# The last tile's down product of an AdaLN block, taken block by block into four banks of 128 tokens

## The edit

For the last tile of the last chunk alone, the seven-product scheme is replaced by the plain eight block products (96 matmuls of 128 by 256 in all; before, 84). The 512 tokens are split in four groups of 128, each with a bank of its own (4, 5, 7 and 0) that holds all 512 output columns. First all of half 0 of the hidden units goes into the four banks, then all of half 1. A bank's result is added to `xs` in one operation and its 256 KB output is issued by itself. A fourth block of z and of the weights (high and low part) is made, and the sums of z for this tile are not made. The tile is written out behind a loop that is one round shorter.

```diff
--- before.py
+++ after.py
@@ -31,6 +31,7 @@
 UNITS = 6
 GU = 4
 PRE_SLOT = 5
+LAST_BANKS = (4, 5, 7, 0)
 BLK = 7
 EPS = 1e-5
 
@@ -211,6 +212,7 @@
         zs_done, zs_hi, zs_lo = (sem(n) for n in ("zs_done", "zs_hi", "zs_lo"))
         d_p1, d_p5, d_q, d_c11, d_v, d_a0, d_c12, d_c21 = (
             sem(n) for n in ("d_p1", "d_p5", "d_q", "d_c11", "d_v", "d_a0", "d_c12", "d_c21"))
+        d_last, x_last = sem("d_last"), sem("x_last")
         dq_copied, dv_copied, dv_saved = (sem(n) for n in ("dq_copied", "dv_copied", "dv_saved"))
         x_c11, x_w, x_v, x_c12, x_c21 = (sem(n) for n in ("x_c11", "x_w", "x_v", "x_c12", "x_c21"))
         wf_done, ws_done, whi_done, wlo_done = (sem(n) for n in ("wf_done", "ws_done", "whi_done", "wlo_done"))
@@ -291,6 +293,19 @@
 
             return [(src, z_blocks(a, s_, blk, blk + 1).rearrange("p (q h u) -> p h q u", q=2, h=2))
                     for blk, src in ((Z11, z32[0][0]), (Z12, z32[1][0]), (Z22, z32[1][1]))]
+
+        def last_weights(a, s_):
+
+            tile = (ffw[1][:, DN_AT:DN_AT + 4096], hc[:, :, :, :].rearrange("p c j n -> p (c j n)").bitcast(F16))[a]
+            return tile[:, 2 * DN_ELEMS + s_ * HD2:2 * DN_ELEMS + (s_ + 1) * HD2]
+
+        def last_z(a, s_):
+
+            return z16[a][:, 2 * BLK * 2 * P + s_ * 2 * P:2 * BLK * 2 * P + (s_ + 1) * 2 * P]
+
+        def last_z_pieces(a, s_):
+
+            return z_pieces(a, s_) + [(z32[0][1], last_z(a, s_).rearrange("p (q h u) -> p h q u", q=2, h=2))]
 
         def pre_part(w, part):
 
@@ -379,7 +394,9 @@
                     load_unit(c, i)
             ov = out.rearrange("(n p) d -> n p d", p=P)
             for n in range(NCH):
-                if n % GC == 0:
+                if n >= NCH - GC:
+                    sp.wait_ge(x_last, n - (NCH - GC) + 1)
+                elif n % GC == 0:
                     for done in (x_c11, x_w, x_v, x_c12, x_c21):
                         sp.wait_ge(done, NT * (NF - 1) + n // GC + 1)
                 sp.dma_start(ov[n], xs[:, n * D:(n + 1) * D]).then_inc(out_done, 16)
@@ -482,6 +499,8 @@
                     for b0, b1 in (((0, 4),), ((4, 5), (5, 7)))[part]:
                         hi, lo = (dn_blocks(par, i - GU, s_, b0, b1) for s_ in range(2))
                         ins = TT(lo, down_f32(wf, b0, b1), hi, ALU.subtract)
+                    if isinstance(c, int) and c == NF - 1 and part == 0:
+                        ins = TT(last_weights(i - GU, 1), wf[:, 0:HD2], last_weights(i - GU, 0), ALU.subtract)
                     ins.then_inc(wlo_done, 1)
 
             def slot(n):
@@ -668,6 +687,8 @@
                     ins = nc.scalar.copy(unit_part(par, i, part, 0), unit_f32(wf, part))
                 else:
                     b0, b1 = ((0, 4), (4, 7))[part]
+                    if isinstance(c, int) and c == NF - 1 and part == 0:
+                        nc.scalar.copy(last_weights(i - GU, 0), wf[:, 0:HD2])
                     ins = nc.scalar.copy(dn_blocks(par, i - GU, 0, b0, b1), down_f32(wf, b0, b1))
                 ins.then_inc(whi_done, 1)
 
@@ -733,10 +754,10 @@
 
                 return v.rearrange("p (h n) -> p h n", h=2)
 
-            def z_hi(s, a):
+            def z_hi(s, a, pieces=z_pieces):
 
                 act.wait_ge(z_done, s * 2 + 2)
-                for src, dst in z_pieces(a, 0):
+                for src, dst in pieces(a, 0):
                     ins = nc.scalar.copy(dst, src)
                 ins.then_inc(zhi_done, 1)
 
@@ -784,11 +805,12 @@
                 act.wait_ge(m7_mm, s + 1)
                 nc.scalar.copy(V_sb, B[2]).then_inc(V_saved, 1)
 
-            def gelu(s, earlier=True):
+            def gelu(s, earlier=True, sums=True):
 
                 act.wait_ge(W_added, s + 1)
                 if earlier:
                     act.wait_ge(zlo_done, s)
+                if earlier and sums:
                     act.wait_ge(zs_done, s)
                 nc.scalar.activation(halves(T[0]), gate_of[0], ACT.Gelu_apprx_tanh, scale=1.0 / W_SCALE).then_inc(th_done, 1)
                 act.wait_ge(m4_mm, s + 1)
@@ -800,6 +822,8 @@
                 for j in range(0, QUADS, 2):
                     s, t = c * QUADS + j, c * NT + j // 2
                     start = first and j == 0
+                    end = last and j == QUADS - 2
+                    pieces = last_z_pieces if end else z_pieces
                     unit = None
                     if j == 2 and not first:
                         unit = (c, UNITS - 1, par)
@@ -836,21 +860,22 @@
                     q_out(s + 1)
                     if not start:
                         act.wait_ge(d_a0, t)
-                    z_hi(s, 0)
+                    z_hi(s, 0, pieces)
                     w_save(s + 1)
                     v_out2(s + 1)
                     if start:
                         modulate2(NCH - 1)
-                    zs_hi_out(s, 0)
+                    if not end:
+                        zs_hi_out(s, 0)
                     if not start:
                         act.wait_ge(x_v, t)
                     v_save(s + 1)
-                    gelu(s + 1)
+                    gelu(s + 1, sums=not end)
                     if start:
                         hi2(NCH - 1)
                     else:
                         act.wait_ge(d_c21, t)
-                    z_hi(s + 1, 1)
+                    z_hi(s + 1, 1, pieces)
                     if start:
                         act.wait_ge(lt_done[1], NCH)
                         act.wait_ge(wo_mm, NCH)
@@ -862,10 +887,6 @@
                 chunk(cp * 2 + 1, 1)
                 chunk(cp * 2 + 2, 0)
             chunk(NF - 1, 1, last=True)
-            zs_hi_out(NF * QUADS - 1, 1)
-            down_q(NF * NT - 1)
-            down_v(NF * NT - 1)
-            down_save(NF * NT - 1)
 
 
         @block.vector
@@ -1174,10 +1195,10 @@
 
                 return v.rearrange("p (h n) -> p h n", h=2)
 
-            def z_lo(s, a):
+            def z_lo(s, a, pieces=z_pieces):
 
                 dve.wait_ge(zhi_done, s + 1)
-                for (src, lo), (_, hi) in zip(z_pieces(a, 1), z_pieces(a, 0)):
+                for (src, lo), (_, hi) in zip(pieces(a, 1), pieces(a, 0)):
                     ins = V.tensor_tensor(lo, src, hi, ALU.subtract)
                 ins.then_inc(zlo_done, 1)
 
@@ -1266,20 +1288,24 @@
                         residual(NCH - 1)
                         k = links[0] - base
                         ln2_normalise(NCH - 1)
-                    k += z_sums(s, base, k, not start)
+                    if not end:
+                        k += z_sums(s, base, k, not start)
                     if not start:
                         x_add_rest(t - 1, (row - 1) % NT)
-                    z_lo(s, 0)
+                    z_lo(s, 0, last_z_pieces if end else z_pieces)
                     if start:
                         lo2(NCH - 2)
                     if j == 0 and not first:
                         k += unit(c, UNITS - 1, base, k)
                     elif j in (2, 4) and not last:
                         k += unit(c + 1, j // 2, base, k)
+                    if end:
+                        x_add_w(t - 1, (row - 1) % NT)
                     z_out(s + 1)
-                    zs_lo_out(s, 0)
-                    k += z_sums(s + 1, base, k)
-                    if not start:
+                    if not end:
+                        zs_lo_out(s, 0)
+                        k += z_sums(s + 1, base, k)
+                    if not start and not end:
                         x_add_w(t - 1, (row - 1) % NT)
                 return k
 
@@ -1291,12 +1317,13 @@
                 assert chunk(cp * 2 + 2, cp * (2 * per) + (base + per)) == per
             chunk(NF - 1, (NF - 2) * per + base, last=True)
             s, t = NF * QUADS - 1, NF * NT - 1
-            z_lo(s, 1)
-            zs_lo_out(s, 1)
             x_add_c21(t - 1, NT - 2)
-            x_add_rest(t, NT - 1)
-            x_add_w(t, NT - 1)
-            x_add_c21(t, NT - 1)
+            z_lo(s, 1, last_z_pieces)
+            for i in range(GC):
+                dve.wait_ge(d_last, i + 1)
+                rows = xrow(NCH - GC + i)
+                V.scalar_tensor_tensor(rows, B[LAST_BANKS[i]], 1.0 / (W_SCALE * MLP_SCALE), rows, ALU.mult,
+                                       ALU.add).then_inc(x_last, 1)
 
 
         @block.tensor
@@ -1606,7 +1633,30 @@
                 else:
                     down_begin(j // 2, 0, 0)
 
-            def chunk(c, par):
+            def last_down(t, par):
+
+                down(6, par, 1, Z22, DT4).then_inc(d_c21, 1)
+                for a in range(2):
+                    pe.wait_ge(zlo_done, t * 2 + (a + 1))
+                    for i, bank in enumerate(LAST_BANKS):
+                        half, q = divmod(i, 2)
+                        if a == 0:
+                            pe.wait_ge((x_c11, x_c12, x_w, z_done)[i], (t, t, t, t * 4 + 4)[i])
```

(26 more changed lines are left out.)

## The computation

```python
# x: (1, 2048, 512); gate and up weights (4096, 512), down weights (512, 4096), as 4-bit codes with scales
x = x + ga * attention(layernorm(x) * (1 + ca) + sa)        # linear attention, 16 heads
h = layernorm(x) * (1 + cb) + sb
gate = einsum("th,nh->tn", h, Wg)
up = einsum("th,nh->tn", h, Wu)
inter = gelu_tanh(gate) * up
x = x + gb * einsum("tn,hn->th", inter, Wd)                 # the down product
```

## Where the time went without the edit

| what | value |
|---|---|
| time, median of 3 (lowest to highest) | 1187.91 us (1185.73 to 1189.05) |
| the profiled execution: time, span | 1191.55 us, 1189.7 us |
| PE busy | 1150.7 us (97%) |
| DVE, ACT, POOL busy | 80%, 53%, 35% |
| chain that ended last | PE 88%, DVE 8%, ACT 2% |
| mean granted TensorE clock | 0.99 |

### Its profile

The page is one execution under the profiler, slowest core; times in us unless marked ns, Lnnn a source line. Parts: engine busy times, 40 slices in busy tenths (PEclk is TensorE's granted clock), DMA queues, the critical chain, the costliest instruction groups (busy, mean ns, idle before and its releaser), DMA issues.

```text
span 1189.7 us, 29414 instructions
## 1 busy us (share of the span) xinstructions
PE 1150.7 (97%) x11792; PEld 978.6 (82%) x11792; DVE 956.6 (80%) x1557; ACT 626.8 (53%) x1193; POOL 414.5 (35%) x475
## 2 busy tenths in 40 slices
PE   5899999999999999999999999999999999999995
PEld 4667776776888888888888888888888888888884
DVE  8968878778888797889779887977897799778554
ACT  7525555654555555555445555555455555455442
POOL 1322344445334243335224433524252344223000
PEclk9989999999999999999999999999999999999998
DMA  9400111113101011011001110101010011000001
GB/s 353 161 2 2 54 47 38 51 59 139 32 19 37 19 37 33 20 37 37 18 20 37 36 36 18 37 18 36 22 52 18 18 37 36 18 18 2 35 36 71
DMA packets 26206, 53.37 MB, mean 45 GB/s; under 512 B 2032, under 2 KB 4080, under 8 KB 25840
## 3 DMA queue, kind: packets, MB, share of 16 engines
q1 hardware_dynamic: 26096, 51.93, 13.1%
HBM read 44.06 MB, written 7.86 MB: 44 GB/s over the span
## 4 chain that ended last, share of the span: by engine, by line
PE 88%; DVE 8%; ACT 2%; issue 1%; POOL 0%; DVEq 0%; ACTq 0%; POOLq 0%
PE banks L1519 48%; PE banks L1530 24%; PE banks L1332 4%; PE banks L1334 3%; PE banks L1333 3%; DVE mp L1098 2%; PE banks L1456 1%; PE banks L1450 1%; PE banks L1324 1%; DVE wa L960 1%; PE banks L1319 1%; DVE stage L915 0%; PE banks L1438 0%; DVE wa L972 0%; DVE wb L986 0%
## 5 line engine op out<-in xcount | busy, mean ns | idle before, releaser
L1519 PE MATMUL banks<-h,wb 128*128 (+1 forms) x2688 | 299.1, 273 | 1.8 <-ACT banks L770 1.8
L1519 PE MATMUL banks<-h,wa 128*128 (+1 forms) x2688 | 299.3, 273 | 1.0 <-ACT banks L770 1.0
L1519 PEld LDWEIGHTS banks<-h,wb 128*128 128x128 f16 x2688 | 262.5, 98 | 33.2 <-ACT banks L770 2.3
L1519 PEld LDWEIGHTS banks<-h,wa 128*128 128x128 f16 x2688 | 262.6, 98 | 32.6 <-ACT banks L770 1.3
L1212 DVE SCALAR_TENSOR_TENSOR mp<-mp,banks 128x512 f32<-128x512 f32 x128 | 84.6, 686 | 53.6 <-ACT mp L793 51.1
L1171 DVE SCALAR_TENSOR_TENSOR xs<-banks,xs 128x512 f32<-128x512 f32 (+1 forms) x128 | 101.7, 816 | 8.5 <-PE banks L1530 8.4
L1332 PE MATMUL banks<-wa 128*128 128x256 f16 (+1 forms) x320 | 96.4, 301 | 2.1 <-DVE wa L1061 2.1
L1530 PE MATMUL banks<-hc,dec 128*128 128x256 f16 x672 | 93.1, 275 | 5.2 <-DVE dec L1181 5.2
L1333 PE MATMUL banks<-wa 128*128 128x256 f16 (+1 forms) x320 | 96.3, 301 | 0.0
L1334 PE MATMUL banks<-wa 128*128 128x256 f16 (+1 forms) x320 | 96.1, 300 | 0.0
L1530 PE MATMUL banks<-wb,mp 128*128 128x256 f16 x672 | 93.0, 275 | 0.0
(11 more groups left out here) (193 smaller groups left out, 2196.0 us busy)
## 6 DMA issues: line engine op xcount, KB each, us to landing
stage<-codes SPq DMA_DIRECT2D x48, 256.0 KB
stage<-scales SPq DMA_DIRECT2D x48, 256.0 KB
h<-wmod SPq DMA_DIRECT2D x6, 1024.0 KB, 12.9
xs<-x SPq DMA_DIRECT2D x8, 512.0 KB, 13.0
out<-xs SPq DMA_DIRECT2D x16, 256.0 KB, 2.6
wa<-w SPq DMA_DIRECT2D x2, 1792.0 KB, 8.1
h<-wqkv SPq DMA_DIRECT2D x3, 1024.0 KB, 14.4
w<-wb SPq DMA_DIRECT2D x4, 448.0 KB, 3.0
```

The lines of the kernel that those rows point to most:

```text
L1519: ins = T_.matmul(out_, w[ws], h[hs], start=start and m == 0 and th == 0 and k == 0, stop=False, skip_group_check=True)
```

## Expected

In the last tile TensorE sets the pace, then waits for z. Matmuls to 1175.7, an add to 1176.5 and 3.0 us of output give 1179.5 against 1189.7, 10.2 us less: 1177.7 us predicted, range 1175.0 to 1181.0.

## Timing with the edit

The kernel now needs 0.79% less time.

| | before | after |
|---|---|---|
| time, median of 4 (lowest to highest) | 1188.2 us (1185.73 to 1189.05) | 1178.22 us (1175.56 to 1178.62) |
| the profiled execution: time, span | 1191.55 us, 1189.7 us | 1175.56 us, 1173.8 us |
| matmuls of the last down product after the last gate and up product | 84 | 96 |
| last gate and up product to the end of the span | 25.13 us | 14.54 us |

The ratio is 0.9921, with a 95% interval of 0.9908 to 0.9933: 0.8% faster, 9.4 us by the ratio and 10.0 us by the medians.

The account below looks back on a forecast made before the run.

Parts of the forecast that it names:

- The gap closes: Last tile, TensorE: 48 matmuls on z's first half take 5.2 us, to 1170.5, filling the 5.24 us wait for z's low half.
- The clock stays up: Last tile, TensorE: without the gap the granted clock should not fall to 0.50 for 5.15 us; a dip gives 1179 to 1182.
- The price of the plain scheme: Last down product, TensorE: 96 matmuls instead of 84, about 0.109 us each; the second 48 end near 1175.7.
- The sums fall out of the queues: Last tile, VectorE and ScalarE: without z's sums, cast and difference, z's low half lands near 1169.2 rather than 1171.23.
- The adds: Behind the last matmul, VectorE: one add of 0.69 us, ending at 1176.5.
- The output: End of kernel: only 256 KB left to send, 2.6 us by the DMA row, 3.0 with issue and final wait.
- The extra weights are hidden: Last chunk, ScalarE and GpSimd: the extra quarter of weights adds about a microsecond, counted as hidden.
- Waits for new instructions: Last tile, written out behind the shortened loop: TensorE waits over 14 us in all, about 1192 us; chance of slower 0.015.

## Looking back

### Why the prediction was right, and the steps that were off

The forecast was 1177.7 us in a range of 1175.0 to 1181.0; 1178.22 us was measured, with a ratio of 0.9921 (0.9908 to 0.9933) to the kernel before. The main cause of the gain: TensorE no longer stands idle for 5.24 us ahead of the last tile's down product, since half of that product now needs only the first half of z, and without the idle stretch its clock does not fall. From the last gate and up product to the last matmul, 18.02 us became 11.30, although twelve more matmuls run there. The whole tail, from that product to the end of the span, went from 25.13 to 14.54 us, 10.59 less. With the order alone taken back (same matmuls, banks and outputs, one wait added) the tail was 5.42 us longer: a wait of 3.72 us and 1.61 us of slower matmuls. With the four outputs alone issued together again it was 2.00 us longer. These two take back 7.4 of the 10.59 us. The rest was read from the traces and not taken back in a run: 1.84 us for the shorter row of adds, and 1.24 us because, even with the wait put back, the last matmul ends 16.78 us behind the last gate and up product and not 18.02 (z ends 2.18 us sooner, which outweighs the twelve matmuls).

- **The gap closes: right.** The forecast put the first 48 matmuls' end 5.9 us behind the last gate and up product and the low half of z at 4.6 us. The trace has the second 48 start at 5.90 and z ready at 4.48, so TensorE is the later one by 1.42 us.
- **The clock stays up: right.** Before, 25 matmuls in 5.15 us at a granted clock of 0.50 (the 1.2 GHz level) followed the gap, and 1.00 (2.4 GHz) stood ahead of it; after, 1.00 to the end. That the gap causes the fall was only argued then. With 46 idle-filling matmuls put in the gap of the kernel before, the clock stayed at 1.00 and the tail was 2.52 us shorter. The Trainium skill, "TensorE: Matmul & The Clock Gate", section "What's actually happening", says that "the default state is throttled, and activity releases the throttle"; this case's traces agree, with 0.50 behind an idle stretch of 5.24 us, 0.56 behind one of 3.72 us, and 1.00 where it was filled.
- **The price of the plain scheme: right.** Twelve more matmuls at 0.109 us are 1.3 us. Forecast for both halves together: 10.5 us; measured: 10.64 us (1159.92 to 1170.56).
- **The sums fall out of the queues: right that they go, and they are worth little once the gap is filled.** The forecast let the work on the sums of z drop out ahead of the low half of z. With that work kept in the changed kernel, z came 1.98 us later (6.46 us behind the last gate and up product, not 4.48), but the tail grew by 0.60 us only, and TensorE waited 0.46 us, as z can be 1.42 us late at no cost. Where TensorE does wait for z it counts in full: in the kernel before, z came 6.66 us behind that product and the wait was 5.24 us; with one wait put back in the changed kernel it came at 4.48 and the wait was 3.72 us.
- **The adds: right.** The forecast had one add behind the last matmul in place of the row of adds. One add of 0.69 us stands behind the last matmul; 2.57 us from the last matmul to the last add's end became 0.73.
- **The output: mis-sized.** The forecast took 3.0 us from the last add to the end; it was 2.51. With the four outputs issued together again it was 4.52 us and the tail 2.00 us longer, so the split is worth 2.0 us, not 1.5. The transfers' median time to landing, 2.0 us where each was issued behind its own add, was 2.5 us where four went together: the forecast had taken its 2.6 us from a median over transfers issued in fours. The Trainium skill, "DMA: Bandwidth & Descriptors", section "Anatomy of one DMA — SWDGE (gpsimd) path", fits one transfer as about 2.0 us plus its bytes at 436 GB/s. By its figures 256 KB would be an estimated 2.6 us, on another issue path than this kernel's; the 2.0 us from issue to landing measured here lie below it.
- **The extra weights are hidden: missed, by 0.47 us.** The forecast counted the extra quarter of the weights as hidden, in a chunk where TensorE waits for nothing but z. In the traces of the changed kernel and of its three variants, TensorE waits 0.5 us once, early in the last chunk; in those of the kernel before, plain and with its gap filled, never. The waits of TensorE between 1040 and 1140 us in the kernel after:

```profile
PE banks L1546 <- DVE mp L1233: 0.5, 1, 0.5
```

  Ahead of it, the three subtractions that make a low half of z took 2.71 us, 2.08 before, while GpSimd was working through the weights with one subtraction more. The rows of VectorE, after and then before:

```profile
1069.94 2.71 DVE L1202 TENSOR_TENSOR mp<-mp 128x256 f16<-128x256 f32 x3 [0.22 <-ACT mp L761]
```

```profile
1075.88 2.08 DVE L1181 TENSOR_TENSOR mp<-mp 128x256 f16<-128x256 f32 x3 [0.52 <-ACT mp L740]
```

  VectorE then reaches the next GELU product 0.6 us later, measured against TensorE's next down block. The rows fit this, but no run had the extra weights alone, so it is argued and not shown. The wait itself is 0.47 us.

The three parts of the tail add up to its 10.59 us: 6.72 up to the last matmul, 1.84 for the adds, 2.03 for the output. With the 0.47 us lost early in the chunk that leaves 10.1 us, against 10.2 us forecast. The forecast's terms were therefore good to half a microsecond each, and two errors, 0.5 us gained at the output and 0.5 us lost on the weights, cancelled.

One thing the forecast had at nothing: a wait of 1.1 us at 282 us, far ahead of the last tile, is in both traces without the change and in none of the four with it (the last section has the rows). That makes about 1.3 us more, so 11.4 us by the traces, where the times say 9.4 to 10.0, with 8.0 to 10.9 as the interval. The difference is within what the clock of a single execution moves, up to 4.8 us. That the time came within 0.6 us of the forecast is therefore luck in part; the mechanism and its size in the tail are not. Waits for new instructions, the feared way to a slower end, did not come: TensorE's rows behind the last gate and up product have no idle time at all.

### What to carry to other kernels

Where a scheme with fewer multiplications needs the whole of its input before its chain can run, compare its saving with what the chain leaves idle at the very end: here 12 matmuls saved (1.3 us) cost a gap of 5.24 us and 2.6 us of half clock behind it. No run kept the seven products and only moved blocks of the first half ahead of the wait, so it is not shown that the plain product is needed to fill the gap. For the last tile, order the product by what is ready first, give each output group its own accumulator, and send each group as it ends. An idle stretch ahead of dense matmuls has two prices, the wait and the low clock after it, and matmuls whose result is thrown away get back the second one alone.

### What the runs showed of the hardware that was not expected

Ahead of the last tile the traces differ by some microseconds for reasons far from the change. Most of it arises behind one wait of TensorE: in all six profiled executions it stands idle for 2.44 us until 63 us, waiting for VectorE. In some of them the granted clock falls behind that wait, in others not. TensorE by stretch in the kernel before, and then in the kernel after (busy, count, granted clock, DMA share, GB/s):

```profile
40.00:60.00 20.00, 17.44 (x290) 0.91 0.11 41
60.00:80.00 20.00, 17.56 (x165) 0.74 0.01 2
```

```profile
40.00:60.00 20.00, 15.75 (x293) 1.00 0.12 41
60.00:80.00 20.00, 17.24 (x237) 1.00 0.01 2
```

From the matmul behind that wait to the same group of matmuls at 76 to 81 us takes 12.93 us in the kernel after, where the clock from 60 to 80 us is 1.00, and 17.76 us in the kernel before, where it is 0.74. In the other four executions it takes 14.31 and 14.48 us at a clock of 0.91, and 16.08 us twice at 0.83. The lower clock from 40 to 60 us costs nothing here: the kernel before, with 0.91, reaches the matmul behind the wait 0.43 us ahead of the kernel after. This lottery is worth up to 4.8 us, half of what the change gives. That is why the effects of half a microsecond to two were read from the last stretch of each trace, from the last gate and up product on, and not from the times. Why the clock falls in one execution and not in the next is open.

A second difference goes with the change. In both executions without it, one matmul at 280 to 282 us starts late, behind a wait for which the profile shows no releaser ("issue"). In the four with the change that wait is missing. The matmul before and after:

```profile
281.71 0.39 PE L1332 MATMUL banks<-wb,ab 128*128 128x512 f16 x1 [1.12 <-issue]
```

```profile
276.04 0.38 PE L1359 MATMUL banks<-wb,ab 128*128 128x512 f16 x1
```

It starts 1.50 us behind the matmul ahead of it in the one and 0.22 us in the other, 1.28 us less. The program is the same at this place in both kernels, so what removes the wait is open; no run separates it from the change. The 4.83 us behind the wait at 63 us, less the 0.43 before it, plus 1.28, less the 0.47 us in the last chunk, are 5.2 of the 5.3 us by which the last gate and up product ends sooner after.
